# A diffusion step on a graph, with the gate divided out of h and the transposes of L taken from memory

## The diff under test

1. h is divided by the gate per row: the kernel works with `N = adj + diag(...)`, without the gate, and `M = gate * N` (which is L). N's transpose times the gate (`MT`) and N make L2T; the gate multiplies the eviction of L2T, the constant rows (`ungate`) and the last sum.
2. The host passes rows 1 to 3 of adj also transposed. MT of those rows is made from loads; only row 0 is still transposed by TensorE.
3. The loads are in the order columns (67 KB), column 0 (256), row 0 (192), fc_w (64), for k = 1 and 2 transposed row (256) and row (192), x (2 x 256), the same for k = 3, b, fc_w transposed.
4. The operand tiles of TensorE come first in memory, with gap tiles between them, instead of among the others.
5. In TensorE's queue the high and low products of row k follow each other, and the last row's products come right behind row 2's, ahead of the transposes of x0 and of the root (the layernorm's) results.
6. The terms of C with odd k (1, 3, 5) are summed on GpSimd; the order of VectorE's and ScalarE's work is new.

```diff
+        gaps = [sb("gap0", [P, GAPS[0]])]
+        N_hi, N_lo = pair("N", [P, T, N])
+        MT_hi, MT_lo = pair("MT", [P, T, N])
+        gaps.append(sb("gap1", [P, GAPS[1]]))
+        L2T_hi, L2T_lo = pair("L2T", [P, T, N])
+        gaps.append(sb("gap2", [P, GAPS[2]]))
+        C_hi, C_lo = pair("C", [P, 2, GIANT, P])
+        gaps.append(sb("gap3", [P, GAPS[3]]))
+        x0_hi, x0_lo = pair("x0", [P, NB, T, D])
+        x0T_hi, x0T_lo = pair("x0T", [P, NB, N])
+        ZT_hi, ZT_lo = pair("ZT", [P, NB, N])
+        S_hi, S_lo = zip(*(pair(f"S{n}", [P, T, NB, D]) for n in range(2)))
...
-            for s in range(1, T):
-                lo, hi = shell_start[s], shell_start[s] + len(shells[s])
-                sp.dma_start(adj_sb[:, lo:hi, :], adj_shells[s]).then_inc(shell_in[s], 16)
+            for k in range(1, T - 1):
+                sp.dma_start(NT_sb[:, k - 1], adjT_rows[k]).then_inc(adjT_in[k], 16)
+                sp.dma_start(N_sb[:, k - 1, P:], adj_rows[k]).then_inc(adj_in[k], 16)
             for b in range(NB):
                 sp.dma_start(xs[:, b], x_rows[b]).then_inc(x_in[b], 16)
+            sp.dma_start(NT_sb[:, T - 2], adjT_rows[T - 1]).then_inc(adjT_in[T - 1], 16)
+            sp.dma_start(N_sb[:, T - 2, P:], adj_rows[T - 1]).then_inc(adj_in[T - 1], 16)
...
+            def add_diag(rows, k, landed, ready):
+                own = slice(k * P, (k + 1) * P)
+                pool.wait_ge(landed[k], 16)
+                nc.gpsimd.tensor_tensor(rows[:, k - 1, own], rows[:, k - 1, own], diag_blocks[:, k - 1, :],
+                                        ALU.add).then_inc(ready[k], 1)
...
+            pool.wait_ge(R_set, 4)
+            for k, most in ((5, 2), (3, 4), (1, 6)):
+                for j in range(2, most + 1):
+                    odd_more(k, j)
...
+            def mt_high(k):
+                act.wait_ge(gate_set, 1)
+                act.wait_ge(NT_ready[k], 1)
+                nc.scalar.activation(MT_hi[:, k], NT_sb[:, k - 1], ACT.Copy, scale=gate[:, k:k + 1]).then_inc(MT_hi_set, 1)
...
-                nc.scalar.activation(L2T_hi[:, m, :], ps_acc[m][:], ACT.Copy).then_inc(L2T_hi_set, 1)
+                nc.scalar.activation(L2T_hi[:, m, :], ps_acc[m][:], ACT.Copy, scale=gate[:, m:m + 1]).then_inc(L2T_hi_set, 1)
...
-            pe.wait_ge(ident_set, 1)
-            transpose_l(0)
+            transpose_n0()
             powers_of_r(3, 4, 1, 4)
             fr(0)
-            l2_high_part(0)
-            transpose_l(1)
-            l2_low_parts(0)
-            transpose_l(2)
-            l2_high_part(1)
-            l2_low_parts(1)
-            transpose_l(3)
-            l2_high_part(2)
-            l2_low_parts(2)
-            fr(1)
+            for k in range(T - 1):
+                l2_high_part(k)
+                l2_low_parts(k)
+            l2_high_part(T - 1)
+            for m in range(T):
+                l2_last(m)
             b_power_rows()
             transpose_x0(0)
+            fr(1)
             transpose_x0(1)
-            l2_last(0)
-            l2_last(1)
-            l2_last(2)
-            l2_last(3)
...
-                nc.vector.tensor_tensor(y[:, t], step_rows(GIANT - 1, t), xq[:, t], ALU.add).then_inc(y_set, 1)
+                nc.vector.scalar_tensor_tensor(y[:, t], step_rows(GIANT - 1, t), gate[:, t:t + 1], xq[:, t], ALU.mult,
+                                               ALU.add).then_inc(y_set, 1)
```

More of the change, by code:

```diff
@@ L41, with build @@
 FILL_R = (5, 5, 1)
[L43 to L53, removed]
+FR_READ = (4, 15)
+C_COMPLETE = 24
+ODD = (5, 3, 1)
+E_MOST = 1e20
+GAPS = (128, 240, 272, 416)
+def build(nc, x0_rows, x1_rows, adj_column0, adj_row0, adj_rows1, adj_rows2, adj_rows3, adjT_rows1, adjT_rows2, adjT_rows3,
+          columns, fc_w, fc_wT, fc_b, out):
+    x_rows = [x0_rows, x1_rows]
+    adj_rows, adjT_rows = [None, adj_rows1, adj_rows2, adj_rows3], [None, adjT_rows1, adjT_rows2, adjT_rows3]
     T, D = x0_rows.shape[1:]
@@ L57, in build @@
     assert D == P and N == 512 and NB == 2 and columns.shape[1] == T + 2 + P
-    shells = shell_blocks(T)
-    shell_start = [sum(len(b) for b in shells[:s]) for s in range(T)]
     with ExitStack() as ctx:
@@ L85, in build @@
         ones, unused = sb("ones", [P, 1]), sb("unused", [P, 2])
-        gap = sb("gap", [P, P], mybir.dt.bfloat16)
         warm = nc.const_aps.tensor(1.0, [P, P], mybir.dt.bfloat16)
         exp_alpha, gate, diag = sb("exp_alpha", [P, T]), sb("gate", [P, T]), sb("diag", [P, T])
[L91 to L95, removed]
+        ungate, sigmoid = sb("ungate", [P, T]), sb("sigmoid", [P, T])
+        diag_blocks, b_ungated = sb("diag_blocks", [P, 2, P]), sb("b_ungated", [P, T, P])
+        eps = sb("eps", [P, 1])
+        NT_sb = sb("NT_sb", [P, T - 1, N])
+        odd, odd_term = sb("odd", [P, len(ODD), P]), sb("odd_term", [P, 2, P])
         u_col = sb("u_col", [P, T])
@@ L136, in build @@
         ps_z = [ps_st[0], ps_acc[0]]
-        cols_in, mats_in, b_in, row_in = sem("cols_in"), sem("mats_in"), sem("b_in"), sem("row_in")
-        shell_in, x_in = [sem(f"shell_in{s}") for s in range(T)], [sem(f"x_in{b}") for b in range(NB)]
+        column_in, row_in, column_copied = sem("column_in"), sem("row_in"), sem("column_copied")
+        cols_in, fc_in, fcT_in, b_in = sem("cols_in"), sem("fc_in"), sem("fcT_in"), sem("b_in")
+        adj_in, adjT_in = [sem(f"adj_in{k}") for k in range(T)], [sem(f"adjT_in{k}") for k in range(T)]
@@ L142, in build @@
+        x_in = [sem(f"x_in{b}") for b in range(NB)]
         ones_set, zeros_set, ident_set, dt_ident_set = (
             sem(n) for n in ("ones_set", "zeros_set", "ident_set", "dt_ident_set"))
[L144 to L147, removed]
+        exp_set, gate_chain, gate_set, diag_set, diag_blocks_set = (
+            sem(n) for n in ("exp_set", "gate_chain", "gate_set", "diag_set", "diag_blocks_set"))
@@ L148, in build @@
+        NT0_done, MT0_hi_set = sem("NT0_done"), sem("MT0_hi_set")
+        N_ready, NT_ready = [sem(f"N_ready{k}") for k in range(T)], [sem(f"NT_ready{k}") for k in range(T)]
+        N_hi_set, N_lo_set, MT_hi_set, MT_lo_set = (sem(n) for n in ("N_hi_set", "N_lo_set", "MT_hi_set", "MT_lo_set"))
         L2T_done, L2T_hi_set, L2T_lo_set = sem("L2T_done"), sem("L2T_hi_set"), sem("L2T_lo_set")
         d_set, wTd_set, R_done, R_set, FR_done = (sem(n) for n in ("d_set", "wTd_set", "R_done", "R_set", "FR_done"))
+        odd_chain, odd_set, odd_added, eps_set = sem("odd_chain"), sem("odd_set"), sem("odd_added"), sem("eps_set")
@@ L203, in _ @@
             ins.then_inc(binomials_set, 1)
[L205 to L208, removed]
+            nc.gpsimd.memset(eps[:], EPS).then_inc(eps_set, 1)
+            pool.wait_ge(diag_set, 1)
+            for k in (1, 2):
+                nc.gpsimd.tensor_tensor(diag_blocks[:, k - 1, :], ident[:], diag[:, k:k + 1].to_broadcast([P, P]),
+                                        ALU.mult).then_inc(diag_blocks_set, 1)
@@ new lines, in _, with odd_first, odd_more @@
+            odd_steps = [0]
+            def odd_first(k):
+                nc.gpsimd.tensor_scalar(odd[:, ODD.index(k), :], R[:, 1, :], DT * comb(k + 1, k), 1.0, ALU.mult,
+                                        ALU.mult).then_inc(odd_chain, 1)
+                odd_steps[0] += 1
+            def odd_more(k, j):
+                tile = odd_term[:, j % 2, :]
+                pool.wait_ge(odd_chain, odd_steps[0])
+                nc.gpsimd.tensor_scalar(tile, R[:, j, :], DT * comb(k + j, k), 1.0, ALU.mult, ALU.mult).then_inc(odd_chain, 1)
+                pool.wait_ge(odd_chain, odd_steps[0] + 1)
+                nc.gpsimd.tensor_tensor(odd[:, ODD.index(k), :], odd[:, ODD.index(k), :], tile, ALU.add).then_inc(odd_chain, 1)
+                odd_steps[0] += 2
@@ L235, in _ @@
                                     binomials[:], ALU.mult).then_inc(b_scaled_set, 1)
+            pool.wait_ge(b_in, 16)
+            for t in range(T):
+                nc.gpsimd.tensor_tensor(b_ungated[:, t, :], b_rows[:], ungate[:, t:t + 1].to_broadcast([P, P]),
+                                        ALU.mult).then_inc(b_ungated_set, 1)
+            pool.wait_ge(R_set, 4)
+            for k, most in ((5, 2), (3, 4), (1, 6)):
+                for j in range(2, most + 1):
+                    odd_more(k, j)
+            pool.wait_ge(odd_chain, odd_steps[0])
+            pool.wait_ge(C_chain, FR_READ[1])
+            nc.gpsimd.tensor_tensor(C[:, 1, 1:GIANT, :], C[:, 1, 1:GIANT, :], odd[:], ALU.add).then_inc(odd_added, 1)
             for t in range(T):
                 pool.wait_ge(q_set, NB * (t + 1))
-                nc.gpsimd.tensor_tensor(xq[:, t], q[:, t, :, GIANT - 1, :], xs[:, :, t, :], ALU.add).then_inc(xq_set, 1)
+                nc.gpsimd.tensor_scalar(gated_q[:, t], q[:, t, :, GIANT - 1, :], gate[:, t:t + 1], 1.0, ALU.mult,
+                                        ALU.mult).then_inc(gated_q_set, 1)
+                pool.wait_ge(gated_q_set, t + 1)
```

(176 more changed lines are left out.)

128 lines of the change are left out of this document (64 added, 64 removed).

## The computation

```python
h0 = relu(layernorm(x))                       # x0, 512 nodes x 128, per batch
h  = h0 @ fc_w.T + fc_b
a  = sigmoid(alpha)[:, None]                  # one number per node (row)
w_eff = (w * clip(d, 0, 1)) @ w.T
dt = 1 / 8
for _ in range(8):
    f = a * 0.5 * (adj @ h - h) + h @ w_eff - h + h0
    h = h + dt * f
out = x + h
```

## Baseline

| what | before |
|---|---|
| device time, median of 3 | 69.39 us (68.72 to 70.16) |
| the profiled execution | 68.73 us, span 66.9 us |
| span of the cores | 66.3 to 66.9 us, clock 0.993 to 1.000 |
| TensorE (PE) busy | 63.4 us, 95% |
| VectorE (DVE) busy | 49.3 us, 74% |
| ScalarE (ACT) busy | 26.9 us, 40% |
| GpSimd (POOL) busy | 9.5 us, 14% |
| loads ahead of x, in order | columns 67, column 0 of adj 256, row 0 192, matrices 128, shells 320, 192 and 64 KB |
| x, after them | 2 x 256 KB |

### Its profile

One profiled execution on the slowest core, in us unless ns is written; L12 is line 12 of the kernel. 1 busy time (PEld: TensorE's weight loads), 2 busy tenths in 40 slices (PEclk: granted clock), 3 DMA queues, 4 the chain that ended last, 5 costly groups with the idle time before them and its releaser, 6 DMA issues.

```text
span 66.9 us, 1145 instructions; the slowest of 8 cores (66.3 to 66.9 us)
## 1 busy us (share of the span) xinstructions
PE 63.4 (95%) x404; PEld 54.6 (82%) x404; DVE 49.3 (74%) x138; ACT 26.9 (40%) x61; POOL 9.5 (14%) x36
## 2 busy tenths in 40 slices
PE   5999999999999999999999999999999999999940
PEld 5986448778848898888999878888899999999930
DVE  0427759998999999999999908998792860890550
ACT  5771449964947993950603000221020630440000
POOL 4380000285400000000000000444040000000000
PEclk9999999999999999999999999999999999999999
DMA  0768960000000092000000000000000000000062
GB/s 0 200 102 263 287 221 25 0 10 0 5 0 2 5 242 71 0 0 0 0 10 0 0 0 0 0 0 0 0 0 0 0 10 0 0 0 0 0 211 102
DMA packets 2177, 2.96 MB, mean 44 GB/s; under 512 B 244, under 2 KB 1532, under 8 KB 2172
## 3 DMA queue, kind: packets, MB, share of 16 engines
q1 hardware_dynamic: 2172, 2.89, 15.1%
HBM read 2.36 MB, written 0.53 MB: 43 GB/s over the span
## 4 chain that ended last, share of the span: by engine, by line
PE 81%; DMA 10%; SPq 2%; DVE 1%; issue 1%
PE ps_acc L367 11%; PE ps_acc L366 11%; PE ps_acc L365 11%; DMA adj_sb<-adj_shell 10%; PE ps_tp L365 6%; PE ps_tp L367 5%; PE ps_tp L366 5%; PE ps_acc L412 4%; PE ps_acc L415 4%; PE ps_st L367 4%; PE ps_st L365 4%; PE ps_st L366 4%; PE ps_acc L407 3%; PE ps_tp L450 3%; PE ps_st L399 2%; PE ps_st L428 2%
## 5 line engine op out<-in xcount | busy, mean ns | idle before, releaser
L305 ACT ACTIVATE S_hi<-S 128x256 fp32r<-128x256 f32 x12 | 5.0, 418 | 18.9 <-DVE S L666 18.9
L365 PE MATMUL ps_acc<-S_hi,L2T_hi 128*128 128x256 f32 x32 | 8.9, 277 | 0.0
L366 PE MATMUL ps_acc<-S_lo,L2T_hi 128*128 128x256 f32 x32 | 8.9, 277 | 0.0
L367 PE MATMUL ps_acc<-S_hi,L2T_lo 128*128 128x256 f32 x32 | 8.9, 277 | 0.0
L567 DVE TENSOR_TENSOR S_lo<-S,S_hi 128x256 fp32r<-128x256 f32 (+1 forms) x14 | 6.9, 507 | 0.3 <-ACT S_hi L305 0.3
L239 POOL TENSOR_TENSOR xq<-q,xs 128x256 f32<-128x256 f32 x4 | 3.0, 738 | 28.9 <-DVE q L656 28.9
L366 PEld LDWEIGHTS ps_acc<-S_lo,L2T_hi 128*128 128x128 f32 x32 | 6.0, 188 | 0.0
L365 PEld LDWEIGHTS ps_acc<-S_hi,L2T_hi 128*128 128x128 f32 x32 | 6.0, 188 | 0.0
L367 PEld LDWEIGHTS ps_acc<-S_hi,L2T_lo 128*128 128x128 f32 x32 | 6.0, 188 | 0.0
L690 DVE SCALAR_TENSOR_TENSOR C<-R,C 128x128 f32<-128x128 f32 x25 | 5.6, 283 | 0.1
L371 PE MATMUL ps_acc<-const-bfloat16-1.0 128*128 128x128 bf16 x36 | 4.3, 299 | 0.8 <-PEq L827 0.8
(11 more groups left out here) (149 smaller groups left out, 162.9 us busy)
## 6 DMA issues: line engine op xcount, KB each, us to landing
xs<-x_rows SPq DMA_DIRECT2D x2, 256.0 KB, 6.7
G<-b_kept SPq DMA_DIRECT2D x1, 512.0 KB, 4.4
out<-y SPq DMA_DIRECT2D x4, 128.0 KB, 1.9
adj_sb<-adj_shell SPq DMA_DIRECT2D x1, 320.0 KB, 6.7
adj_sb<-adj_column SPq DMA_DIRECT2D x1, 256.0 KB, 2.6
adj_sb<-adj_row SPq DMA_DIRECT2D x1, 192.0 KB, 4.5
adj_sb<-adj_shell SPq DMA_DIRECT2D x1, 192.0 KB, 6.7
mats<-matrices SPq DMA_DIRECT2D x1, 128.0 KB, 5.6
```

The costliest lines, as they stand in the source:

```text
L305: nc.scalar.activation(S_hi[(s + 1) % 2][:, t], S[:, t], ACT.Copy).then_inc(S_hi_set, 1)
L365: nc.tensor.matmul(o, a[0], b[0], start=start, stop=False)
L366: nc.tensor.matmul(o, a[0], b[1], start=False, stop=False)
L367: return nc.tensor.matmul(o, a[1], b[0], start=False, stop=stop)
```

## A guess before measuring

TensorE, busy for 63.4 of 66.9 us, was taken to bound the kernel. 69.39 - 2.14 (transposes, earlier start) - 0.9 (layout) + 0.4 (waiting for x) = 66.75 us; predicted 66.7 us, range 65.0 to 68.9.

## On the chip

Run time went up by 6.5%.

| what | after |
|---|---|
| device time, median of 4 runs | 73.96 us (73.28 to 74.42), before 69.13 us |
| ratio to before, undisturbed runs | 1.0646, 95% interval 1.0544 to 1.0749 |
| the profiled execution | 73.63 us, span 71.8 us |
| spans of the cores | 69.7 to 71.8 us; four cores at clock 1.000 took 69.7 to 70.2, four at 0.976 took 71.2 to 71.8 |
| PE, DVE, ACT, POOL busy | 64.3, 49.1, 29.2, 27.4 us |

The ratio is that of the two undisturbed runs of the four (73.28 and 73.63 us), the median that of all four. The 69.13 us of the kernel before is the median of four runs, the three known before and one more.

A forecast was written before the change was run, and what follows sets the result against it.

The forecast's parts named there:

- the first of the argument: Whole kernel: TensorE bounds it, so what counts is what leaves TensorE's queue or lets it start earlier; no size of its own.
- The odd powers go to an idle GpSimd: Sums of C with odd k: moved to GpSimd, which was taken as idle; no time was put on it.
- Three transposes less and an earlier start: TensorE's start: transposes of rows 1 to 3 go (1.59 us), 0.55 us idle ahead of them goes; 2.14 us gained.
- The loads and the late x: Loads: rows land before TensorE wants them; x comes 2 to 3 us later, its normalisation costing 0.4 us of waiting.
- The layout: TensorE's operand tiles in the steps' products: new addresses could give at most 2.2 us; 0.9 us of gain taken.
- The other side: Loads at 200 GB/s, late x holds x0's transposes by 2.5 us, layout gives nothing: 69.8 us; chance of slower 0.07.

## Afterwards

### Why the prediction was wrong

**The main cause, which the prediction lacked.** The change moved one operation on VectorE, the low part of Z of batch 0 (Z = L x0; the low part is what is left after its rounded high part), from ahead of the sums of C to behind nine of them and a low part of x0T. This operation frees the bank in which TensorE writes the third tile row of step 0. TensorE stood there for 2 us (its first product there at 34.17 us), and on four of the eight cores of the profiled execution the clock then fell to 1.2 GHz for 3.4 us, which cost 1.5 us more. The wait was that long because VectorE's sums were also slowed by GpSimd (below). With the operation put back where it was, and all else of the change kept, the kernel took 70.17 instead of 73.96 us; with small products in the wait, so that TensorE did not idle, it took 72.39 us; and the same move made in the kernel before took that from 68.8 to 70.48 us. The step that failed is the first of the argument, that what counts is what leaves TensorE's queue or lets it start earlier. That holds only while every other engine delivers in time. VectorE was busy for 19.8 of the 20 us from 16 to 36 us before the change, so the order of its work was as tight as TensorE's, and the prediction read the new order of TensorE only.

**"The odd powers go to an idle GpSimd", put at nothing: wrong.** GpSimd was idle, but its work is not free for VectorE. The nine sums of C ahead of the late operation took 3.10 us beside it and 2.02 alone, a mean of 0.34 and 0.22 us. With nine odd terms left out of GpSimd's work and nothing else changed, the kernel took 70.87 instead of 73.96 us; with the order of Z mended first, it went from 70.17 to 69.14. The Trainium skill says on the page "GPSIMD Engine Reference", section "Specifications", that GpSimd's interfaces to SBUF are shared with VectorE and contend with VectorE instructions that have two SBUF inputs. A sum of C has two, and the trace agrees. It also shows that the slowing is not even: seven of the nine sums lasted 0.28 or 0.29 us, as alone; one lasted 0.55 us and one 1.10 us, the latter beside GpSimd's 1.14 us addition of the odd sums to C (at 30.69 us). Without the nine terms this addition came at 24.5 us and met a low part of x0 instead, which took 1.20 instead of 0.69 us. So what is priced here is as much the moment of that one addition as the number of sums.

**Three transposes less and an earlier start, 2.14 us: right where it was looked at, gone 6 us later.** The last row's products began at 16.61 us (forecast 16.7), and L2T was through over 2 us earlier in TensorE's queue. But the first product for Z began at 25.67 us against 25.62 before. Between 19.4 and 26 us TensorE was busy for 4.7 of 6.6 us. It waited for the normalised x and for the sums that free the bank of the second first S (the starting value of the steps for batch 1). This lead was on the path only up to the next thing that TensorE needs from others, and the chain of the layernorm did not get shorter: it got longer. With the order mended and the odd sums left out the kernel took 69.14 us against 68.8 before. That the rest is the lateness of the normalised x is read from the waits, and no run isolated it.

**The loads and the late x: no wait for a load, and x late for another reason.** The forecast was that x comes 2 to 3 us later and that this costs 0.4 us. No wait of TensorE in the L2T products has a load behind it, and the last rows landed by 13.0 us on core 0 (forecast 14.6). But x itself was hardly later. On core 0 its halves, issued at 4.5 and 4.9 us, landed at 10.4 and 11.0 us, where they had landed at 10.6 and 11.2; on all eight cores the second half landed at 11.0 to 12.5 us, before at 10.2 to 11.2. Only 256 KB more stand ahead of it in the queue, since the loads for k = 3 come behind it; at 283 GB/s that is an estimated 0.9 us. The 2 to 3 us are what all the 768 KB more of adj would take (an estimated 2.7 us). From the view of the tile of x in the kernel after:

```profile
L665 DVE BATCH_NORM_STATS2 stats<-xs x8: 269/271/281, 12.3 to 13.7; 128x6 f32<-128x128 f32 x8
...
L197 SPq DMA_DIRECT2D xs<-x_rows x2: 432/432/433, 4.5 to 4.9; - x2
...
DMA to landing us min/median/max: 5.9/6.0/6.1
```

The statistics of x began at 12.3 us, 1.3 us after it had landed, because VectorE still made the low parts of rows 1 and 2; before, they began at 10.6 us. So the late x is the order and the load of VectorE once more. The normalised x came at 20.7 us (18.8 before), with the four normalisations at 0.47 us each instead of 0.33 (GpSimd multiplied the rows of b meanwhile); the forecast wanted it by 19.5. On core 0 TensorE waited 0.7 us for it and then 1.2 us for the sums behind it, 1.9 us where 0.4 were put.

**The layout, 0.9 us of gain: no such gain.** With all operand tiles at their old addresses steps 1 to 3 took 16.37 or 16.97 us on the cores at full clock, as with the new ones, and the q took 11.14 us before and 11.16 after. The 0.112 us a product from which the forecast started was also read too low: 143 products include some that only overlap the ends of the 16.0 us, and the chain of waits has 144 in 16.37 us, 0.1137 each.

**The other side.** The way to a slower kernel that the prediction named went by slow loads and a late x, 69.8 us. The measured way went by VectorE's order and ends 4 us later.

The sum as measured, by medians: 2.2 us for the wait, 1.6 for the half clock, 1.0 for what GpSimd's sums still cost behind the mended order, together the 4.8 us from 73.96 to 69.14. Two things in it are softer than they look. Some 0.3 of the 1.0 us go with a clock of 0.81 that two cores had in the one kernel and none in the other: between the medians of the cores without it the difference was 0.7 us. And the parts depend on the order in which they are taken out, as the late operation and GpSimd's sums lengthen the same wait. The 2.1 us of TensorE's shorter queue were lost in the waits of 19 to 26 us.

### What to carry to other kernels

When a change reorders the work of an engine that is busy all the time, go through its new queue operation by operation and ask for each who waits for it: a wait that frees a PSUM bank is as hard as one for data, and it does not show in the kernel before, where it was met in time. Work handed to an idle GpSimd has to be priced by what it does to VectorE's operations with two SBUF inputs that run at the same moment. A lead won early is worth only the distance to the next operand from another chain; find the last of these and shorten that chain first.

### What the runs showed of the hardware

- An idle time of 2.0 to 2.1 us in the changed kernel was followed by a granted clock of 0.50 for 3.4 us on four of its eight cores and not on the other four. Idle times of 1.2 to 1.5 us (the late low part in the kernel before, eight cores, all at clock 1.00 from 33 to 42 us) and of 1.1 us (the changed kernel without the odd sums) were followed by no fall. The clock fell between 0.2 us before TensorE had taken up its work again (core 5, at 33.96 us, first product at 34.15) and 1.3 us after (core 3, 35.63 and 34.32). What sets the moment, and which cores are hit, stays open. The Trainium skill says on the page "TensorE: Matmul & The Clock Gate", section "What's actually happening", that activity releases a throttle that is the default; that small products in the wait kept the clock at 1.00 agrees with it.
- Steps 1 to 3 took either 16.37 or 16.97 us at a granted clock of 1.00, with the same code and the same addresses, by core and execution (six and two of eight cores in the changed kernel, eight and none in the kernel before, seven and one in the kernel before with its low part of Z late). That is 0.1137 and 0.1178 us a product, and no run told what chooses.
- Some cores showed a third granted clock late in the kernel, in the profiled executions only on cores 4 to 7: two cores with the low part of Z moved ahead, two with the wait filled, four with the old layout. In the first of these core 4 had 0.81 from 48 to 50 us while TensorE was busy all the time, and its steps 1 to 3 took 17.46 us. A part of the measured times of these kernels comes from it, and no run told what brings it.
